# Last pass of a graph network on one core: residual, total and the leading run's sum made by TensorE

### Which function is being tuned?

```python
alpha = leaky_relu(a_src[src] + a_dst[dst], negative_slope=0.2)   # edges and self loops
amax  = segment_max(alpha, dst)
ex    = exp(alpha - amax[dst])
denom = segment_sum(ex, dst)
msg   = xp[src] * (ex / denom[dst])[..., None]
out   = elu(segment_sum(msg, dst) + bias)
x     = layernorm(x + out)
```

### What does the change do?

Three sums move to TensorE, which adds products into PSUM (tiles `cps`, `tot` and `v`, now in PSUM):

- the residual v = ident x xd + ident x ex, in place of POOL's `add`;
- the total tot = ident x t1 + ident x acc, in place of DVE's `totals`; the quotient reads it from PSUM and is written to a new tile `quo`;
- the leading run's sum: for each tile cps += pick x V, where `pick` is the identity scaled by `meta["lead"]` (1 where the edge belongs to the partition's first run), written by ACT, a new instruction per tile. It replaces DVE's `keep_lead`.

The lags grow by one to three iterations. The rings keep their length, `tot` has two slots. In the other passes nothing moves; `segments` keeps the tile `lead` that it computed already.

```diff
@@ self_sums, GpSimd
-                wait(pool, s_el, at.count(1, 1 - RING))
+                wait(pool, s_tot, at.count(1, 1 - RING))
                 pool.tensor_tensor(heads(t1[:, s, :]), heads(xd[:, l, F:2 * F]), each_head(mine(at)), ALU.mult).then_inc(s_own, 1)
-            def add(at):
...
-                pool.tensor_tensor(v[:, s, :], ex[:, s, :], xd[:, l, 0:F], ALU.add).then_inc(s_v, 1)
...
-            run_unrolled(pool, [(0, own), (6, put), (3, add)], T + 1)
+            run_unrolled(pool, [(0, own), (7, put)], T + 1)
@@ self_sums, TensorE
-            sums.carry_over(pe, carry)
+            pe.matmul(cps[:, 0:W], env["zcol"][:, 0:P], env["zwide"][:, 0:W], start=True, stop=True)
+            def leads(at):
...
+                s = at.slot(RING)
+                pe.wait_ge(s_pick, at.count(1, 1))
+                pe.wait_ge(s_m, at.count(1, 1))
+                pe.matmul(cps[:, 0:W], pick[:, s, :], V[:, at.col, 0:W].rearrange("p o f -> p (o f)"),
+                          start=False, stop=True, skip_group_check=True).then_inc(s_lead, 1)
+            def totals(at):
+                s, b = at.slot(RING), at.slot(2)
+                wait(pe, s_quot, at.count(1, -1))
+                pe.wait_ge(s_own, at.count(1, 1))
+                pe.matmul(tot[:, b, 0:F], ident, t1[:, s, :], start=True, stop=False)
+                pe.wait_ge(s_sum, at.count(1, 1))
+                pe.matmul(tot[:, b, 0:F], ident, acc[:, s, 0:F], start=False, stop=True).then_inc(s_tot, 1)
+            def residual(at):
+                s, l = at.slot(RING), at.slot(LONG)
+                wait(pe, s_out, at.count(1, 1 - RING))
+                pe.wait_ge(s_l[l], at.uses(LONG, 32, 32))
+                pe.matmul(v[:, s, 0:F], ident, xd[:, l, 0:F], start=True, stop=False)
+                pe.wait_ge(s_el, at.count(1, 1))
+                pe.matmul(v[:, s, 0:F], ident, ex[:, s, :], start=False, stop=True).then_inc(s_v, 1)
+            run_stages(pe, [(0, leads), (0, totals), (4, residual)], T + 1, unroll=LONG, behind=LONG)
@@ self_sums, ScalarE
+            def picks(at):
...
+                wait(act, s_lead, at.count(1, 1 - RING))
+                act.activation(pick[:, s, :], ident, ACT.Copy, scale=meta["lead"][:, at.col]).then_inc(s_pick, 1)
...
-            run_stages(act, [(3, norm), (0, exps)], T + 1)
+            run_stages(act, [(0, picks), (6, norm), (3, exps)], T + 1)
@@ self_sums, VectorE
-            def totals(at):
-                s = at.slot(RING)
-                dve.wait_ge(s_own, at.count(1, 1))
-                dve.tensor_tensor(t1[:, s, :], t1[:, s, :], acc[:, s, 0:F], ALU.add).then_inc(s_tot, 1)
...
-                dve.tensor_tensor(heads(t1[:, s, :]), heads(t1[:, s, :]), each_head(rr[:, s, :]), ALU.mult).then_inc(s_quot, 1)
+                wait(dve, s_el, at.count(1, 1 - RING))
+                dve.tensor_tensor(heads(quo[:, s, :]), heads(tot[:, at.slot(2), 0:F]), each_head(rr[:, s, :]), ALU.mult).then_inc(s_quot, 1)
...
-            run_stages(dve, [(0, sums.messages), (3, elus), (0, add), (4, stats), (0, sums.keep_lead), (0, denominators),
-                             (4, aggregate), (1, totals), (0, reciprocals), (4, last), (1, quotients)],
-                       T + 1)
+            run_stages(dve, [(0, messages), (4, elus), (0, add), (5, stats), (0, denominators), (5, aggregate), (1, quotients),
+                             (0, reciprocals), (5, last)], T + 1)
```

More of the change, by code:

```diff
@@ L614, in _ @@
             for key in range(2):
-                r, meta = env["srec"][key], env["meta"][key]
+                r, meta, lead = env["srec"][key], env["meta"][key], env["meta"][key]["lead"]
                 k = r[:, :, key]
@@ L2178, in self_sums @@
     finite = ph.sb("finite", [P, T, H1])
-    xd, acc, lead = ph.sb("xd", [P, LONG, F + FA]), ph.sb("acc", [P, RING, W]), ph.sb("lead", [P, W])
+    xd, acc, pick = ph.sb("xd", [P, LONG, F + FA]), ph.sb("acc", [P, RING, W]), ph.sb("pick", [P, RING, P])
     den, rr = ph.sb("den", [P, RING, H1]), ph.sb("rr", [P, RING, H1])
-    t1, ex, v, out = (ph.sb(n, [P, RING, F]) for n in ("t1", "ex", "v", "out"))
+    t1, quo, ex, out = (ph.sb(n, [P, RING, F]) for n in ("t1", "quo", "ex", "out"))
+    ident = env["ident"][0:P, 0:P]
     st, mv, neg, q, lnq, r, nm = (ph.sb(n, [P, RING, k]) for n, k in (("st", 6), ("mv", 2), ("neg", 1), ("q", 1), ("lnq", 1), ("r", 1), ("nm", 1)))
-    cps = ph.ps("cps", [P, 512])
+    cps, tot, v = ph.ps("cps", [P, 512]), ph.ps("tot", [P, 2, 512]), ph.ps("v", [P, RING, 512])
     s_l, s_w = [ph.sem(f"kept_rows{k}") for k in range(LONG)], [ph.sem(f"stored{k}") for k in range(RING)]
@@ L2187, in self_sums @@
                             "init", "hold", "steps0", "rsqrt"))
-    sums = Sums(ph, nc.vector, meta, V, V[:, :, F:W], acc, None, lead, cps[:, 0:W], H1)
+    s_m, s_sum, s_pick, s_lead, s_c = (ph.sem(n) for n in ("messages", "summed", "picked", "lead_summed", "carried"))
     def heads(ap):
@@ L2244, in _ @@
             act.activation(loop[:, :, :], loop[:, :, :], ACT.Exp).then_inc(s_a, 1)
+            def picks(at):
+                if at.is_lead:
+                    return
+                s = at.slot(RING)
+                wait(act, s_lead, at.count(1, 1 - RING))
+                act.activation(pick[:, s, :], ident, ACT.Copy, scale=meta["lead"][:, at.col]).then_inc(s_pick, 1)
             def exps(at):
@@ L2269, in _, with messages @@
             dve.wait_ge(s_a, 3)
-            dve.wait_ge(s_init, 2)
+            dve.wait_ge(s_init, 1)
+            def messages(at):
+                if at.is_lead:
+                    return
+                rows = V[:, at.col, 0:F].rearrange("p o (h c) -> p (o h) c", h=H1)
+                dve.tensor_tensor(rows, rows, each_head(V[:, at.col, F:W].rearrange("p o h -> p (o h)")), ALU.mult).then_inc(s_m, 1)
             def add(at):
+                s = at.slot(RING)
                 wait(dve, s_tot, at.count(1, 1 - RING))
                 wait(dve, s_den, at.count(1, 1 - RING))
-                sums.add(at)
+                if at.is_lead:
+                    dve.wait_ge(s_c, 1)
+                    dve.tensor_copy(acc[:, s, :], cps[:, 0:W]).then_inc(s_sum, 1)
+                    return
+                dve.wait_ge(s_m, at.count(1, 1))
+                wait(dve, s_sum, at.count(1))
+                dve.scalar_tensor_tensor(out=acc[:, s, :], in0=acc[:, (s - 1) % RING, :], scalar=meta["same"][:, at.col],
+                                         in1=V[:, at.col, 0:W].rearrange("p o f -> p (o f)"), op0=ALU.mult, op1=ALU.add).then_inc(s_sum, 1)
             def denominators(at):
                 s = at.slot(RING)
-                dve.wait_ge(sums.summed, at.count(1, 1))
+                dve.wait_ge(s_sum, at.count(1, 1))
                 wait(dve, s_rr, at.count(1, 1 - RING))
@@ L2303, in elus @@
                 dve.wait_ge(s_ex, at.count(1, 1))
-                dve.scalar_tensor_tensor(out=ex[:, s, :], in0=ex[:, s, :], scalar=1.0, in1=t1[:, s, :], op0=ALU.min, op1=ALU.max).then_inc(s_el, 1)
-            stats, aggregate, last = row_moments(dve, v, s_v, st, s_st, mv, s_mv, q, neg, s_q, s_out, s_hold)
-            run_stages(dve, [(0, sums.messages), (3, elus), (0, add), (4, stats), (0, sums.keep_lead), (0, denominators),
-                             (4, aggregate), (1, totals), (0, reciprocals), (4, last), (1, quotients)],
-                       T + 1)
+                dve.scalar_tensor_tensor(out=ex[:, s, :], in0=ex[:, s, :], scalar=1.0, in1=quo[:, s, :], op0=ALU.min, op1=ALU.max).then_inc(s_el, 1)
+            stats, aggregate, last = row_moments(dve, v[:, :, 0:F], s_v, st, s_st, mv, s_mv, q, neg, s_q, s_out, s_hold)
+            run_stages(dve, [(0, messages), (4, elus), (0, add), (5, stats), (0, denominators), (5, aggregate), (1, quotients),
+                             (0, reciprocals), (5, last)], T + 1)
     ph.end()
@@ L2348, in graph_net @@
         meta = [{
-            "same": sb(f"same{k}", [P, T]), "lead_end": sb(f"lead_end{k}", [P, T]), "emit": sb(f"emit{k}", [P, T + 1]),
+            "same": sb(f"same{k}", [P, T]), "lead": sb(f"lead{k}", [P, T + 1]), "lead_end": sb(f"lead_end{k}", [P, T]), "emit": sb(f"emit{k}", [P, T + 1]),
             "node": sb(f"node{k}", [P, T + 1], I32), "other": sb(f"other{k}", [P, T], I32),
```

23 lines of the change are left out of this document (8 added, 15 removed).

### What did one profiled run look like?

One profiled execution on the slowest core, in us unless ns is written; L12 is line 12 of the kernel. 1 busy time (PEld: TensorE's weight loads), 2 busy tenths in 40 slices (PEclk: granted clock), 3 DMA queues, 4 the chain that ended last, 5 costly groups with the idle time before them and its releaser, 6 DMA issues. The chain is left out here.

```text
span 4763.8 us, 90855 instructions
## 1 busy us (share of the span) xinstructions
PE 3204.6 (67%) x16514; PEld 2413.6 (51%) x16514; DVE 3460.4 (73%) x12339; ACT 2663.8 (56%) x6336; POOL 3034.6 (64%) x2926
## 2 busy tenths in 40 slices
PE   4999934447999988777777767777699577720000
PEld 2799812226888865555555545555588444410000
DVE  7788733335555559999999988888755666611998
ACT  0688712224666558878887758878644255510444
POOL 0466668883443337777777768888778355565888
PEclk9999955558999989999999977777699799965555
DMA  1788723333444448888888733333355266642343
GB/s 41 193 237 237 207 71 80 79 79 116 159 162 163 158 159 268 261 263 260 261 261 262 245 93 99 98 98 99 99 128 128 77 180 178 179 111 70 110 110 93
DMA packets 450180, 734.76 MB, mean 154 GB/s; under 512 B 171319, under 2 KB 284845, under 8 KB 450028
## 3 DMA queue, kind: packets, MB, share of 16 engines
q1 hardware_dynamic: 276204, 571.18, 39.8%
q0 software_dynamic: 173824, 162.17, 14.1%
HBM read 351.68 MB, written 389.16 MB: 156 GB/s over the span
## 5 line engine op out<-in xcount | busy, mean ns | idle before, releaser
L1209 PE MATMUL nodes_xp<-w_self,nodes_x3T 128*125 128x256 f32 x1600 | 448.4, 403 | 232.3 <-DVE nodes_elu L1315 232.3
L1081 POOL TENSOR_TENSOR mlp_r_parts<-mlp_r,mlp_r_parts 128x500 fp32r<-128x500 f32 x200 | 253.5, 1267 | 405.0 <-ACT mlp_r_parts L1067 395.7
L1345 POOL TENSOR_SCALAR nodes_x<-nodes_u,nodes_r,nodes_nm 125x256 f32<-125x256 f32 x800 | 448.3, 574 | 79.1 <-DVE nodes_nm L1308 79.1
L1209 PEld LDWEIGHTS nodes_xp<-w_self,nodes_x3T 128*125 128x125 f32 x1600 | 268.4, 187 | 312.3 <-issue 196.1
L1353 POOL TENSOR_TENSOR nodes_v<-nodes_elu,nodes_x 125x512 f32<-125x512 f32 x200 | 253.7, 1269 | 221.9 <-DVE nodes_elu L1315 220.8
L775 PE MATMUL gram<-gin_both,gin_am 125*128 125x257 f32 x404 | 206.1, 665 | 267.7 <-DVE gin_both L758 255.4
L1106 DVE BATCH_NORM_STATS2 mlp_stats<-mlp_y 128x500 f32 (+1 forms) x200 | 136.2, 681 | 256.9 <-ACT mlp_y L1057 256.9
L178 POOL DMA_INDIRECT by_src<-rank_recs,rank_place x100 | 119.7, 1197 | 289.9 <-DVE rank_recs L504 289.3
L775 PEld LDWEIGHTS gram<-gin_both,gin_am 125*128 125x128 f32 x404 | 118.1, 322 | 355.7 <-issue 324.2
L1020 PE MATMUL mlp_y<-mlp_hT,mlp_w 128*128 128x500 f32 x1200 | 297.0, 396 | 1.9 <-DVE mlp_hT L1100 1.2
L1020 PE MATMUL mlp_y<-mlp_r_parts,mlp_w 128*128 128x500 f32 x1200 | 287.3, 388 | 0.8 <-ACT mlp_y L1057 0.8
(11 more groups left out here) (397 smaller groups left out, 11588.9 us busy)
## 6 DMA issues: line engine op xcount, KB each, us to landing
X<-nodes_x SPq DMA_DIRECT2D x200, 448.0 KB
Y<-mlp_y SPq DMA_DIRECT2D x100, 500.0 KB
nodes_y<-Y SPq DMA_DIRECT2D x100, 500.0 KB
rank_xin<-x SPq DMA_DIRECT2D x100, 448.0 KB
XP<-rank_xc SPq DMA_DIRECT2D x100, 448.0 KB
mlp_h<-XP SPq DMA_DIRECT2D x100, 448.0 KB
nodes_x<-x SPq DMA_DIRECT2D x100, 448.0 KB
out<-nodes_out SPq DMA_DIRECT2D x100, 448.0 KB
```

The lines of the kernel that those rows point to most:

```text
L1081: pool.tensor_tensor(rp[:, s, 1, m, :], r[:, s, m, :], rp[:, s, 0, m, :], ALU.subtract).then_inc(s_rp, 1)
L1209: pe.matmul(xp[:, b, j, :], x3T[:, s, k, P * j:P * j + P], w_self[:, k, 0:F], start=(k == 0), stop=False)
L1345: pool.tensor_scalar(dst[:, s, j, :], u[:, s, j, :], r[:, s, k, j:j + 1], nm[:, s, k, j:j + 1], ALU.mult, ALU.add).then_inc(done, 1)
```

### How long did it take before?

| | |
|---|---|
| median of 3 runs | 4757.65 us |
| profiled execution, its own time | 4765.5 us |
| its span | 4763.8 us |
| last pass in it, first load to last scatter's end | about 4403 to 4764 us |
| 100 running-sum steps of that pass, start of first to start of last | 4408.3 to 4742.5 us |
| busy in 4500 to 4560 us | DVE 59.46, POOL 52.55, ACT 30.17, PE 0.00 of 60 us |

### Faster or slower?

Faster: a run takes 1.4% less time than it did.

The changed kernel takes 4685.49 us, the median of 4 runs (4677.92 to 4700.41), against 4755.31 us (4750.59 to 4759.39) for the kernel before, also 4 runs. The ratio is 0.9857, with a 95% interval of 0.9842 to 0.9871. That is 69.8 us less. The forecast was 4698 us with a range of 4668 to 4736.

What follows compares the result with a forecast made beforehand. VectorE's instruction stream was taken to bound the last pass: 2.35 us plus a 0.42 us hold by GpSimd gives 2.77 against 3.376 us an iteration. Over 100 iterations, with start and end, -60 us: 4698 us, range 4668 to 4736.

Steps and rivals of the forecast that it cites:

- VectorE's own stream sets the pace: Last pass: VectorE's instructions, start to next start, bound each iteration; 3.36 us before, 2.35 us after without GpSimd's hold.
- The hold, 0.42 us: Last pass: GpSimd's `own` holds a two-input VectorE instruction 0.42 us an iteration, bounds 0 to 0.80; forecast case, chance 0.48.
- its end would be tied to the end of `own`: Profile sign: one of VectorE's two-input instructions is long and ends with GpSimd's `own`.
- no hold: Rival: `own` falls beside instructions it doesn't disturb, TensorE sets the pace at 2.57 us; 4678 us, chance 0.2.
- whole hold: Rival: each `own` keeps VectorE for its full 0.80 us, pace 3.15 us; 4736 us, chance 0.15.
- TensorE, 2.57 us: Last pass: ten fp32 product instructions a tile at 0.257 us each, hidden behind VectorE with 0.2 us to spare.
- The quotient from PSUM, 0.40 us: VectorE's quotient, now reading PSUM, takes 0.40 us start to next start, against 0.33 from SBUF.
- The turn of the loop, 0.05 us: VectorE's loop turns add an estimated 0.05 us per iteration to the 2.30 us sum of its instructions.
- ScalarE and GpSimd hidden: ScalarE at 2.14 us with the new pick at 0.35, GpSimd at 2.32 us, both under VectorE's; pick costed at nothing.
- The clock: TensorE starts at half clock and is granted full clock within a few tiles; low-clock rival 4930 us, chance 0.07.
- The 3 us that I allowed for the start: Start of the last pass: tiles cost 5.1 us rather than 2.77 until TensorE's clock rises; 3 us, between 0 and 8.
- The sum: Whole execution: -61 us from 100 iterations 0.61 us shorter, with start 3 and end -2, together -60.

Runs made afterwards that it cites:

- own_memset: Changed kernel with GpSimd's `own` replaced by a memset that reads nothing, leaving the node's own row out: pace 2.314 us, 4648.4 us, one run.
- own_behind_den: Changed kernel with `own` also waiting for den of its own tile, all work kept: pace 2.335 us, 4650.85 us.
- sums_only: Half of the change: TensorE makes the total and the leading run's sum, GpSimd keeps the residual's add: pace 2.824 us, 4700.45 us.
- own_after_elu: Changed kernel with the old wait put back, `own` waiting also for elu(t-4): pace 2.560 us, 4671.33 us.
- own_after_den: Changed kernel with `own` also waiting for den of the tile before: pace 2.710 us, 4691.71 us.
- own_twice: Changed kernel with a second `own` per tile on GpSimd, into a tile nobody reads: pace 3.185 us, 4733.91 us, one run.

### Why was the prediction right, and where it was off?

- **VectorE's own stream sets the pace, and the two sums leave it: right.** Predicted 2.35 us free of GpSimd; with nothing to hold it the pace was 2.314 (own_memset).
- **The hold, 0.42 us: the size was right, and of the three cases the likeliest came.** 2.710 - 2.314 = 0.396 with the mean, 0.42 in the iteration shown (`self_ex` 0.83 against 0.41). It moved from den to `self_ex` or the running sum. That its end would be tied to the end of `own` was not so: `self_ex` ended 0.28 us later. The rival "no hold" (2.57) failed because TensorE is not at 2.57 and `own` does meet a two-input instruction each time. The rival "whole hold" (3.15) failed: of `own`'s 0.80 us VectorE lost 0.42. The Trainium skill, SBUF — State Buffer, section "Who interferes with whom", calls it an exclusive lock, and says that against a VectorE instruction with two inputs in SBUF only a GpSimd instruction that reads SBUF takes part. On the second point the runs agree (the memset of own_memset held nobody). On the first they don't decide. `own` begins at 4551.80 while messages are in flight (until 4552.13), and it takes 0.80 us and not the 0.61 of own_behind_den, so some of its 0.80 us is likely a wait of its own, and how long it keeps the other out no row shows. What failed is the step from that rule to a price: the loss is not the whole duration of the GpSimd instruction.
- **TensorE, 2.57 us: the one term that was clearly mis-sized.** It measured 2.17 us for ten instructions, 0.2165 each and not the 0.257 that I read from the node pass. So the spare time was more than 0.5 us at the measured pace and not 0.2. It cost the forecast nothing, since it was hidden either way, but the rival "no hold" would have been 2.31 us.
- **The quotient from PSUM, 0.40 us:** 0.34 from start to next start (4553.88 to 4554.22), near the lower bound. The row of the attention pass was the wrong one of the two to lean on. Stats to aggregate was 0.54 (4553.21 to 4553.75) for 0.55. The aggregate's own step was 0.13 and not 0.09 (4553.75 to 4553.88). With the hold the steps summed to 2.72 in the forecast and to 2.70 in the iteration shown.
- **The turn of the loop, 0.05 us: right.** From messages to messages the changed kernel takes 2.63 to 2.71 us in most iterations and some 2.92 in every fourth, a mean of 2.75 over 4440 to 4600. The mean over all 100 is 2.71, as the first tiles are quicker.
- **ScalarE and GpSimd hidden: right.** The pick took 387 ns for 0.35. ScalarE waits for VectorE's `neg` and GpSimd for ScalarE's output in each iteration shown. The loads were never waited for in it.
- **The clock: right.** Products from 4391.39 on, 1.00 from 4396 on, within three tiles. The 3 us that I allowed for the start were not paid: the first six running sums stand 2.0 to 2.1 us apart (4391.28 to 4401.51 is 10.23 us), closer than later ones, since the later stages have nothing to do yet. The end did not give 2 us either (21.3 and 21.5 us).
- **The sum.** -60 was predicted; the last pass gave -65.9, and the medians stand 69.8 apart. What lies between the last two is within the spread of the attention pass. The time came out 12.5 us below the 4698 forecast: 9.8 by this difference, 2.3 because the median of before is 4755.31 with its fourth run, the rest by rounding. How close a total comes is in part chance here, as the four runs of the changed kernel alone stand 22.5 us apart; the pace of the last pass is the better test, 2.77 against 2.71.

What stays open: what the scatter does at the moment at which it holds den, why the granted clock of the attention pass differs from run to run, and which of VectorE and GpSimd sets the pace of sums_only.

### What carries over to other kernels?

Read a sum by start-to-next-start and look for a small instruction that takes several times its own length: here a 4-element one showed, at 0.57 us for 0.15, that GpSimd stood in VectorE's way, and in the changed kernel that was worth 0.4 us an iteration. Here moving work off an engine moved such a hold rather than removing it. Where it went was decided by what the GpSimd instruction waits for: a wait that placed it beside instructions with at most one input in SBUF gave 0.375 us (own_behind_den), another that made its result late gave only 0.15 (own_after_elu), and one that was already met gave nothing (own_after_den). And compare a pass by its own pace: the rest of the same program differed by 10 us and more from run to run, with TensorE's granted clock.

### What was not expected of the hardware?

- An `own` costs VectorE about 0.4 us whichever two-input instruction it meets: den with its 4 elements lost 0.42, `self_ex` with 256 lost 0.42. Two `own` in a row cost messages 0.57 and `self_ex` 0.41 in the iteration shown.
- GpSimd's scatter can hold a two-input instruction as well: den took 0.60 us in own_twice where it began 0.53 to 0.56 us into a scatter, and 0.14 where it began 0.31 or 0.32 into it.
- `own` itself takes 0.61 us beside a PSUM input and 0.80 where both collide.
- A full-clock fp32 product of 256 columns came every 0.433 us in this pass, less than the 0.51 for two instructions in the node pass.
- A 256-wide VectorE instruction on fp32 with one input in PSUM takes the same 0.34 us from start to next start as its neighbours from SBUF (messages 4551.71 to 4552.05).
- GpSimd's scatter takes 1.19 us with VectorE quiet at the end of the pass, 1.23 in the changed kernel's steady state, and 1.34 in the kernel before.
